# Stacking the rounded and the remainder part of the projected queries for one product of 128 rows

### What is the reference?

```python
q_hk  = (hidden_q @ Wq.T).reshape(b, s, H, K)        # hidden_q is the layernorm of x
q_big = jnp.einsum('bshk,hkq->bshq', q_hk, w_kc_q)
q_r   = jnp.einsum('bshq,hqr->bhsr', q_big, W_qr)    # R = 64
k_r   = jnp.einsum('bld,hdr->bhlr', kv_rope, W_kr)   # D_C = 128
scores = jnp.einsum('bhsr,bhlr->bhsl', q_r, k_r)
```

### What was edited?

The products upper by upper and upper key weight by lower query of a head become one product of 128 rows: `qra` holds head a's upper part in rows 0 to 63 and its lower part in rows 64 to 127, `qrb` holds head b's parts the other way round, and `wkrh` holds the upper key weights of every head twice, in both halves of the rows. The third product stays one of 64 rows. The rounding and the subtraction are each written as two instructions of 64 partitions. The key weights' own rounding becomes four instructions and its subtraction two. `f_kr` now lies in the memory that `qra` and `qrb` take later.

```diff
@@ -334,21 +334,23 @@
 
         wq_rh = qm("wq_rh", [P, DCH, H * R], F32R)
         wq_rl = qm("wq_rl", [P, DCH, H * R], F32R)
-        wkrh = qm("wkrh", [P, HP, DC], F32R)
+        wkrh = qm("wkrh", [P, H, DC], F32R)
         wkrl = qm("wkrl", [P, HP, DC], F32R)
         nTh, nTl = [], []
         for i in range(2):
             nTh.append(qm(f"nTh{i}", [P, DCH, PT], F32R))
             nTl.append(qm(f"nTl{i}", [P, DCH, PT], F32R))
-        qrh = [qm(f"qrh{i}", [P, PT], F32R) for i in range(2)]
-        qrl = [qm(f"qrl{i}", [P, PT], F32R) for i in range(2)]
+        under = ExitStack()
+        f_kr = under.enter_context(nc.sbuf_tensor("f_kr", [P, HP, DC], F32))
+        under.close()
+        qra = [qm(f"qra{i}", [P, PT], F32R) for i in range(2)]
+        qrb = [qm(f"qrb{i}", [P, PT], F32R) for i in range(2)]
         xs = [qm(f"xs{i}", [S, D]) for i in range(2)]
         fold = ExitStack()
 
         def fm(name, shape, dt=F32):
             return fold.enter_context(nc.sbuf_tensor(name, shape, dt))
 
-        f_kr = fm("f_kr", [P, HP, DC])
         f_a = [fm(f"f_a{i}", [P, R]) for i in range(2)]
         f_q = [fm(f"f_q{i}", [P, QCH * K + QCH * R + D]) for i in range(FR)]
         f_o = [fm(f"f_o{i}", [P, DC + D]) for i in range(FR)]
@@ -368,8 +370,9 @@
         kvh = [kvh0, sm("kvh1", [LP, LB, DC], F32R)]
         kvl = [kvl0, sm("kvl1", [LP, LB, DC], F32R)]
         kvTh, kvTl = [kvTh0, kvTh1], [kvTl0, kvTl1]
-        qpTh = [sm(f"qpTh{i}", [P, UC], F32R) for i in range(2)]
-        qpTl = [sm(f"qpTl{i}", [P, UC], F32R) for i in range(2)]
+        qpTh1, qpTl1 = sm("qpTh1", [P, UC], F32R), sm("qpTl1", [P, UC], F32R)
+        qpTh = [sm("qpTh0", [P, UC], F32R), qpTh1]
+        qpTl = [sm("qpTl0", [P, UC], F32R), qpTl1]
         soft.close()
         att.close()
 
@@ -506,6 +509,10 @@
 
             return 2 * p + m // HP, m % HP // 2
 
+        def wkr_heads(w, a, half):
+
+            return w[half * R:(half + 1) * R, :, :].rearrange("r (n a) d -> r n a d", a=2)[:, :, a, :]
+
         def nT_at(region, n):
 
             return (0, n) if region == "fold" else ((n[0] + 1) % 2, n[1])
@@ -808,7 +815,11 @@
                     nc.scalar.copy(qpTh[n % 2][:, :], qpf[n % 2][:, :]).then_inc(q_upper, 1)
                 elif kind == "wkr":
                     act.wait_ge(wkr_in, 16)
-                    nc.scalar.copy(wkrh[:, :, :], f_kr[:, :, :]).then_inc(wkr_upper, 1)
+                    for a in range(2):
+                        for to in range(2):
+                            last = nc.scalar.copy(wkr_heads(wkrh[:, :, :], a, to),
+                                                  f_kr[a * R:(a + 1) * R, :, :])
+                    last.then_inc(wkr_upper, 1)
                 elif kind == "fb":
                     bank, m = plan.use(region, 0, kind, n)
                     act.wait_ge(ready[bank], m + 1)
@@ -832,7 +843,8 @@
                 elif kind == "qr":
                     bank, m = plan.use(region, turn(region, g), "qr", n)
                     act.wait_ge(ready[bank], m + 1)
-                    nc.scalar.copy(qrh[n % 2][:, :], banks[bank][:, 0:PT]).then_inc(qr_upper, 1)
+                    nc.scalar.copy(qra[n % 2][0:R, :], banks[bank][0:R, 0:PT])
+                    nc.scalar.copy(qrb[n % 2][R:P, :], banks[bank][R:P, 0:PT]).then_inc(qr_upper, 1)
                 elif kind == "qp":
                     bank, m = plan.use(region, turn(region, g), "qp", n, 0)
                     act.wait_ge(ready[bank], m + 1)
@@ -996,8 +1008,10 @@
                 elif kind == "qr":
                     bank, m = plan.use(region, turn(region, g), "qr", n)
                     dve.wait_ge(qr_upper, g * 2 * HP + n + 1)
-                    nc.vector.tensor_tensor(qrl[n % 2][:, :], banks[bank][:, 0:PT], qrh[n % 2][:, :].bitcast(F32),
-                                            ALU.subtract).then_inc(free[bank], 1)
+                    nc.vector.tensor_tensor(qra[n % 2][R:P, :], banks[bank][0:R, 0:PT],
+                                            qra[n % 2][0:R, :].bitcast(F32), ALU.subtract)
+                    nc.vector.tensor_tensor(qrb[n % 2][0:R, :], banks[bank][R:P, 0:PT],
+                                            qrb[n % 2][R:P, :].bitcast(F32), ALU.subtract).then_inc(free[bank], 1)
                 elif kind == "qp":
                     bank, m = plan.use(region, turn(region, g), "qp", n, 1)
                     dve.wait_ge(ready[bank], m + 1)
@@ -1012,8 +1026,11 @@
                     nc.vector.tensor_copy(colb[:, :], cols[:, 0:2]).then_inc(colb_made, 1)
                 elif kind == "wkr":
                     dve.wait_ge(wkr_upper, 1)
-                    nc.vector.tensor_tensor(wkrl[:, :, :], f_kr[:, :, :], wkrh[:, :, :].bitcast(F32), ALU.subtract
-                                            ).then_inc(wkr_split, 1)
+                    for a in range(2):
+                        h = slice(a * R, (a + 1) * R)
+                        last = nc.vector.tensor_tensor(wkrl[h, :, :], f_kr[h, :, :],
+                                                       wkr_heads(wkrh[:, :, :].bitcast(F32), a, a), ALU.subtract)
+                    last.then_inc(wkr_split, 1)
                 elif kind == "fa":
                     bank, m = plan.use(region, 0, kind, n)
                     dve.wait_ge(ready[bank], m + 1)
@@ -1181,13 +1198,17 @@
                     else:
                         qb, qn = plan.use(region, turn(region, g), "qr", n)
                         pe.wait_ge(free[qb], qn + 1)
-                    for j in range(2):
+                    w = n % HP
+                    for j, both in enumerate((qra, qrb)):
                         bank, m = plan.use(region, turn(region, g), kind, n, j)
                         pe.wait_ge(free[bank], m)
+                        nc.tensor.matmul(banks[bank][:, 0:PT], wkrh[:, 2 * w + j, :], both[n % 2][:, :], start=True,
+                                         stop=False)
+                    for j, both in enumerate((qra, qrb)):
+                        bank, m = plan.use(region, turn(region, g), kind, n, j)
                         h = slice(j * R, (j + 1) * R)
-                        w = n % HP
-                        split(banks[bank][:, 0:PT], [(wkrh[h, w, :], wkrl[h, w, :], qrh[n % 2][h, :], qrl[n % 2][h, :])]
-                              ).then_inc(ready[bank], 1)
+                        nc.tensor.matmul(banks[bank][:, 0:PT], wkrl[h, w, :], both[n % 2][h, :], start=False,
+                                         stop=True).then_inc(ready[bank], 1)
                 elif kind == "fa":
                     bank, m = plan.use(region, 0, kind, n)
                     pe.wait_ge(free[bank], m)
```

### What does the profiler show before the change?

How to read it: one execution, slowest core, us unless ns; L and a number is a source line. 1 busy time by engine, 2 the same in 40 slices (tenths; PEclk the granted TensorE clock), 3 DMA queues, 4 the chain that set the end, 5 groups by cost and what they waited for, 6 DMA issues and landing times.

```text
span 1740.4 us, 27411 instructions
## 1 busy us (share of the span) xinstructions
PE 1585.3 (91%) x8677; PEld 1233.2 (71%) x8677; DVE 987.4 (57%) x2253; ACT 757.5 (44%) x1895; POOL 679.3 (39%) x556
## 2 busy tenths in 40 slices
PE   6899999899999999999999999999999867777776
PEld 5677777788888888888888788888888743333332
DVE  3556564566666666666666666666666542323322
ACT  2333333655555555555555555555555311111111
POOL 1000000655555555554554555454555212222322
PEclk8999999999999999999999999999999968888888
DMA  7644453214221111121112111211211059988885
GB/s 245 208 162 157 160 171 135 65 46 145 73 62 47 57 59 53 46 61 57 52 46 72 46 51 56 59 48 56 59 50 47 29 173 292 304 285 284 290 290 128
DMA packets 78703, 205.58 MB, mean 118 GB/s; under 512 B 8491, under 2 KB 34373, under 8 KB 71429
## 3 DMA queue, kind: packets, MB, share of 16 engines
q1 hardware_dynamic: 68702, 184.92, 32.6%
q0 software_dynamic: 7264, 18.09, 4.5%
q10 hardware_dynamic: 2630, 1.43, 0.3%
HBM read 150.52 MB, written 53.90 MB: 117 GB/s over the span
## 4 chain that ended last, share of the span: by engine, by line
PE 47%; DMA 16%; DVE 15%; issue 11%; ACT 9%; POOL 1%; DVEq 0%; ACTq 0%; POOLq 0%; SPq 0%
PE bank L1285 36%; DMA out_rows<-ysum,si 13%; ACT prob L779 5%; DVE probTl L914 5%; DVE negmax L904 3%; PE bank L1238 3%; ACT ctxTh L791 2%; DMA f_q<-in_wquery 2%; DVE ctxTl L920 2%; PE bank L1153 1%; DMA xg<-n_rows,gi 1%; PE bank L1384 1%; PE bank L1277 1%; DVE mask L981 1%; ACT qpTh L808 1%
## 5 line engine op out<-in xcount | busy, mean ns | idle before, releaser
L779 ACT ACTIVATE prob<-bank,negmax 128x375 f32<-128x375 f32 x448 | 255.8, 574 | 418.2 <-DVE negmax L904 418.2
L699 POOL TENSOR_TENSOR prob<-prob,rinv 128x1500 f32<-128x1500 f32 x112 | 301.0, 2687 | 258.5 <-DVE rinv L909 258.5
L704 POOL TENSOR_TENSOR qpTl<-qpf,qpTh 128x512 fp32r<-128x512 f32 x112 | 144.3, 1288 | 255.2 <-ACT qpTh L808 255.2
L904 DVE TENSOR_REDUCE negmax<-bank 128x1 f32<-128x375 f32 x448 | 226.8, 539 | 27.6 <-PE bank L1285 19.8
L914 DVE TENSOR_TENSOR probTl<-bank,probTh 125x512 fp32r<-125x512 f32 x336 | 211.1, 684 | 16.3 <-ACT probTh L786 16.0
L920 DVE TENSOR_TENSOR ctxTl<-bank,ctxTh 128x512 fp32r<-128x512 f32 (+1 forms) x128 | 78.5, 624 | 239.0 <-ACT ctxTh L791 239.0
L1285 PE MATMUL bank<-w_oh,ctxTh 128*112 128x512 f32 x512 | 203.2, 397 | 2.9 <-DVE x L939 1.5
L1285 PE MATMUL bank<-w_ol,ctxTh 128*112 128x512 f32 x512 | 202.1, 395 | 0.0
L1285 PE MATMUL bank<-w_oh,ctxTl 128*112 128x512 f32 x512 | 202.0, 395 | 0.0
L786 ACT CAST probTh<-bank 125x512 fp32r<-125x512 f32 x336 | 173.7, 594 | 1.3 <-PE bank L1238 1.3
L1285 PE MATMUL bank<-probTh,kvh 125*128 125x512 f32 (+1 forms) x384 | 148.8, 387 | 26.6 <-DVE kvTl L930 26.6
(11 more groups left out here) (144 smaller groups left out, 2932.3 us busy)
## 6 DMA issues: line engine op xcount, KB each, us to landing
w13s<-in_w SPq DMA_DIRECT2D x32, 1536.0 KB, 7.7
qp_rows<-qst SPq DMA_DIRECT2D x32, 896.0 KB, 4.2
qpf<-qp_rows SPq DMA_DIRECT2D x96, 256.0 KB, 2.7
w2s<-in_w SPq DMA_DIRECT2D x32, 768.0 KB, 10.4
f_q<-in_wquery SPq DMA_DIRECT2D x16, 544.0 KB, 4.1
n_rows<-n2w SPq DMA_DIRECT2D x32, 252.0 KB, 2.4
xs<-in_x SPq DMA_DIRECT2D x32, 224.0 KB, 4.3
x<-in_x SPq DMA_DIRECT2D x32, 224.0 KB, 2.6
```

Of the source, the lines that this page charges most:

```text
L699: nc.gpsimd.tensor_tensor(prob[n % 2][:, :, :], prob[n % 2][:, :, :], rinv[:, n % 2, :].rearrange("s (h l) -> s h l", l=1).broadcast_to([P ...
L704: nc.gpsimd.tensor_tensor(qpTl[n % 2][:, :], qpf[n % 2][:, :], qpTh[n % 2][:, :].bitcast(F32), ALU.subtract).then_inc(q_split, 1)
L779: nc.scalar.activation(prob[n % 2][:, j, :], banks[bank][:, 0:L], ACT.Exp, bias=negmax[:, n % 2, j:j + 1], accum_out=rsum[:, n % 2, j:j + ...
L904: nc.vector.tensor_reduce(negmax[:, n % 2, j:j + 1], banks[bank][:, 0:L], AX.X, ALU.max, negate=True).then_inc(max_done, 1)
```

### How long did it take before?

| what | value |
|---|---|
| time, median of 3 runs | 1740.3 us (1738.91 to 1740.47) |
| the profiled execution's own time | 1742.28 us, span 1740.4 us |
| mean granted TensorE clock | 0.958 (1.00 in each stretch from 74 to 300 us) |
| PE busy, whole span | 1585.3 us (91%) |
| PE, DVE, ACT busy from 100 to 140 us | 40.00, 23.45, 14.29 us of 40 |
| ACT rounding of q_r, L835, 128x448, x64 | 0.53 us each |
| DVE subtraction for q_r, L999, 128x448, x64 | 0.62 us each |
| ACT and DVE copies of qp's results, L840 and L1005 | 0.53 and 0.62 us each |
| PE waits for the folding's weights (f_q) from 20 to 76 us | 10.7 us in 9 waits |

### Faster or slower?

The edit cost 1.4% of the run time.

| | before | after |
|---|---|---|
| median | 1739.61 us (1738.86 to 1740.47, 4 runs) | 1763.64 us (1760.88 to 1766.68, 4 runs) |
| ratio after to before | | 1.0138, 95% interval 1.0118 to 1.0159 |
| profiled execution: its own time, span | 1742.28, 1740.4 us | 1761.85, 1760.0 us |
| first product of `qr` at | 70.71 us | 70.81 us |
| first product of the scores at | 301.93 us | 321.67 us |

The changed kernel is 24 us slower by the medians and 19.6 us by the spans of the two profiled executions. Those 19.6 us lie between the first product of `qr` and the first scores, 231.2 us before and 250.9 us after; the folding ahead and all that follows are equal within 0.2 us. The other 4.4 us are not inside the traces but in where the two profiled executions lie: that of the kernel before took 2.7 us more than its median, that of the changed kernel 1.8 us less than its own.

The account below looks back on a forecast made before the run. The prediction took gapless TensorE work in the projection as the bound; 0 (products) + 6 (layernorm) + 1 (last step) + 1.5 (folding) made about 8.5 us more, 1748.5 us, range 1738 to 1757 us.

Parts of the forecast that it names:

- What bounds the stage: Projection, about 76 to 302 us: TensorE busy without a gap at full clock, so only its sequence or waits count.
- Six products to four is no gain: TensorE in the projection: still three places of 0.20 us and two height changes; 0 expected, at best 6 us.
- The way to a faster kernel that the prediction named: Projection: full-height products follow at 0.20 us and layernorm's slack holds; 6 us go, 2 come, 1736 us; chance of faster 0.15.
- The layernorm's lateness: VectorE in the projection: layernorm one us later, 0.3 us late for TensorE's 28 transposes, some already relieved; 6 us more.
- the last step: End of the projection: the doubled rounding and subtraction are exposed there; 1 us more.
- The products that read the halves: TensorE in the projection: the product reading the rounded and subtracted queries comes 3.1 us after its input and has room.
- The folding: Ahead of the projection: added key-weight casts and subtraction delay folded queries 3.6 us, over half hidden by weight loads; 1.5 us.

### Why was the prediction wrong?

The prediction was 1748.5 us, in a range of 1738 to 1757; measured were 1763.64 us, 1.38% above the kernel before (1.18% to 1.59%). It was forecast to be slower and was; the size was almost three times the forecast, 24 us in place of 8.5. (The 8.5 us, added to the 1740.3 us of the kernel before, give 1748.8, a slip that changes nothing.)

**The main cause of the measured outcome.** The rounding and the subtraction of the projected queries became two instructions each. Each works on half the partitions but on the same 448 columns, so each takes as long as the whole one did. Behind them on VectorE stands a layernorm that TensorE waits for before it transposes the result, 28 times. The stretch in which the queries are projected took 231.2 us before and 250.9 in the changed kernel. The kernel before with only these instructions halved took 251.5 us there (about 1.6 of them from a stretch of 4 us at a granted clock of 0.50 to 0.60); the changed kernel with these instructions whole again took 231.5 us.

**What bounds the stage** was said rightly: TensorE was busy without a gap, and only its sequence and its waits count.

**Six products to four is no gain** was forecast, and held: one cluster of them takes 1.11 us before and after, because products of 64 rows on different halves of the array run side by side, so that six take three places of 0.20 us, and two full ones and a pair take three as well. The Trainium skill, page "TensorE: Matmul & The Clock Gate", part 3 on packing small matmuls, states that weight loads for a row group that does not conflict are pulled ahead and such products overlap; the trace agrees, with pairs starting 0 to 0.01 us apart (188.46 and 188.47). The way to a faster kernel that the prediction named, full-height products following without the change of height, came in half: the first of them follows at 0.20 in place of 0.30 us, but the product behind the last pair comes 0.40 us after it, in place of 0.30.

**The layernorm's lateness is the step that failed, by its size.** The prediction had VectorE about 1.0 us later with a layernorm that had been ready 0.66 us before TensorE took it (its slack), so 0.3 us of waiting at each of 28 transposes, reduced by the stalls before them to 6 us in all. What came was 17.8 us. The distances from the last product to the transposes grew by 20.6 us in all, and 2.8 us of that are there with the new products alone (0.40 for 0.30 us behind the pair); the rest is waiting. With the 1.2 us of the last step it makes 19.0 of the 19.6 us by which the stretch grew. Three things were wrong in that term:

- The added time was 1.28 us, not 1.0. The two casts started 0.54 us apart; the two subtractions held VectorE for 1.29 us (180.85 to 182.14), where the single one had let its successor start after 0.55 us. The prediction took an overlap of neighbours for granted that the halved instructions lose. The kernel before:

```profile
182.00 0.62 DVE L999 TENSOR_TENSOR qrl<-bank,qrh 128x448 fp32r<-128x448 f32 x1 [0.53 <-ACT qrh L835]
182.55 0.61 DVE L1005 COPY qst<-bank 128x448 f32<-128x448 f32 x1
```

- With 1.28 us against 0.66 us of slack the wait is mostly 0.6 to 0.7 us at 21 of the 28 places, double the forecast: near a threshold, 0.3 us in the added time doubled what came through it. Earlier stalls did not relieve these.
- At the other 7, in the step right behind another step with transposes, the wait is 0.4 us, and no relief by the earlier stall explains it: with that earlier stall nearly gone, in the changed kernel with a signal after each cast, which lets VectorE start 0.54 us earlier, it was as long. There VectorE works without a pause from its first subtraction to the end of the layernorm, 4.1 us in place of 3.3, in a step that had been 3.79 us long. The prediction had no term for VectorE's own work being longer than the step.

That the slack is a threshold was shown from both sides, for the places with the longer wait. With only the casts halved (0.54 us, under the 0.66 us of slack) the kernel took 1741.03 us against 1737.76 us, ratio 1.0012 (0.9995 to 1.0029), and its distances ahead of the transposes added up to 9.7 us against 9.1. With the whole change and a signal after each cast, so that VectorE starts 0.54 us earlier, it took 1747.56 us, ratio 1.0049 (1.0034 to 1.0063), and the distances fell from 29.6 to 18.5 us in all, at 20 of the 28 places from about 1.1 to about 0.55 us: 0.74 us of added time against 0.66 us of slack leaves about 0.1 us of waiting behind the 0.40.

**The products that read the halves** had room, as forecast: TensorE waited for the halves only in the last step. That step was forecast at 1 us and measured 1.2: TensorE's wait went from 0.47 to 1.64 us.

**The folding** was forecast at 1.5 us for the key weights' added casts and subtraction; what it cost stays open. In the two profiled executions the projection began 0.1 us later, though the four casts took 4.21 us in place of 1.05: TensorE waited 1.9 us once for VectorE, and its waits for the weights from memory fell from 10.7 to 7.0 us. But the clock granted there was higher in the changed kernel (0.94 against 0.91), and in the traces of all kernels the projection began between 70.5 and 74.6 us with the single key weights and between 70.8 and 78.3 us with the doubled ones. With doubled weights alone the kernel had a ratio of 1.0002 (0.9981 to 1.0024), so 3 us less to 4 us more; that rules out neither 0 nor 1.5 us. The prediction's working was short here too: three more casts of 1.05 us and one more subtraction of 1.22 add up to 4.4 us, not 3.6.

**What stays open.** The medians differ by 24.0 us and the two profiled executions by 19.6, because that of the kernel before was 2.7 us above its median and that of the changed kernel 1.8 us below its own. The new products with whole instructions came out at ratios of 1.0047 (1.0028 to 1.0066) and 1.0025 (1.0001 to 1.0050) over the kernel before, with no difference beyond 0.3 us in the projection. By an estimate from the executions' clocks, about half of that goes with a mean granted clock lower by 0.003 and 0.002; the changed kernel's four executions had 0.956 to 0.960 as well, where 42 executions of the kernel before had 0.962 on average. Whether the new products cause this is not shown. The halved instructions alone, whose profiled execution has the full 20.3 us, do not show all of that in their median (1751.64 against 1737.76 us), and their mean clock was no lower (0.962). Nothing here explains those few microseconds.

### What carries over to other kernels?

Count products by the places they take on TensorE, read from the distance between starts, not by their number: small ones may already be sharing a place. An elementwise instruction cut in two across partitions costs twice, so a layout that needs the halves in different places is paid on ScalarE and VectorE. And when work is added to an engine that looks half idle, measure for each of its results how long before its reader it is ready: up to that slack the addition is free (0.54 us cost nothing clear of the noise here), beyond it the excess is paid wherever the reader comes that early. Then count that engine's own work in the busiest step: where it is longer than the step, starting earlier gives nothing back.

### What did the runs show of the hardware?

- An instruction over 64 partitions took as long as one over 128: ScalarE's cast of 448 columns 0.527 against 0.533 us, VectorE's subtraction 0.618 and 0.626 against 0.625 us.
- Neighbours on VectorE overlapped by 0.07 to 0.09 us where they began at the same partition, and not where they did not. The full subtraction let the next instruction start after 0.55 us of its 0.62. In the kernel with halves in place, the layernorm (partitions from 0) let the first half start after 0.46 us of 0.55, but the second half, which starts at partition 64, and what followed it started only after 0.62 and 0.66 us. In the changed kernel, where the first half writes from partition 64, that one too waited for the end: 0.57 us after the layernorm began. The Trainium skill, page "VectorE: DVE Perf Modes", section "Two Vector instructions with no wait between them", states as a model that an instruction starts only when every earlier one has finished if an input or the output begins in another group of 32 partitions than the last one in the same memory did; the trace agrees in all these places.
- Two products of 64 rows on different halves of the array start within 0.02 us of each other. In the kernel before they did so although the program issues all three products of the first head ahead of those of the second: the six started two by two, at 185.13, 185.44 and 185.64 us. Passing from full height to them took 0.30 us from start to start, where full-height neighbours are 0.20 apart; the full-height product behind a single pair came 0.40 us after it. The Trainium skill, page "TensorEngine Tiling (Array Packing)", under its key properties, says that a change of tiling mode drains the engine; the added 0.1 and 0.2 us here fit that.
- Executions of one kernel differed in time together with their mean granted clock: of 23 of the kernel before, the two at 0.957 took 1745.33 and 1747.89 us, the one at 0.966 took 1731.94 us.
